# Neighbourhood attention: keys split 112 and 64 in place of 88 and 88, with the two tails of 64 in one block

## What was changed

The first 112 keys of each query tile make one block (the transpose takes 128 columns, of which 112 are used), and the last 64 keys of both tiles share one block of 128 partitions: tile 0 on partitions 0 to 63, tile 1 on 64 to 127. So a unit's turned probabilities take 3 x 128 columns of 128 partitions in place of 4 x 128 columns of 88. The turn of the 64 keys is a product with the identity as moving operand. The value products of the tails take 64 partitions each, and two waits order them against each other.

```diff
-KEY_HALF = KEYS // 2
+KEY_TAIL = 64
+KEY_HEAD = KEYS - KEY_TAIL
+PT_COLS = TPI * P + P
...
-        pt = view(23688, 4 * 512)[0:KEY_HALF].rearrange("p (r l) -> p r l", r=4)
-        vz_all = sb("vz_all", [P, 2048])
-        vz = vz_all[0:KEY_HALF].rearrange("p (u h c) -> p u h c", u=8, h=HEADS)
+        pt = view(23688, 4 * PT_COLS).rearrange("p (r l) -> p r l", r=4)
+        vz_all = sb("vz_all", [P, 6 * 256])
+        vz = vz_all[:].rearrange("p (u h c) -> p u h c", u=6, h=HEADS)
...
-            src, dst = bank(5 + u % 2)[0:KEY_HALF], pt[:, u % 4]
+            src, dst = bank(5 + u % 2)[:, 0:PT_COLS], pt[:, u % 4]
...
+                to = bank(0 if im else 5)
                 for t in of_image(im):
-                    for kb in range(2):
-                        k0 = im * SEQ + KEY_ROW0[t % 2] * SIDE + kb * KEY_HALF
-                        o = (2 * (t % TPI) + kb) * CH
-                        last = pe.matmul(bank(0 if im else 5)[0:KEY_HALF, o:o + CH], xt[:, k0:k0 + KEY_HALF], w_v[:], start=True, stop=True)
+                    w = t % TPI
+                    k0 = im * SEQ + KEY_ROW0[w] * SIDE
+                    pe.matmul(to[:, w * CH:w * CH + CH], xt[:, k0:k0 + P], w_v[:], start=True, stop=True)
+                for t in of_image(im):
+                    w = t % TPI
+                    k1 = im * SEQ + KEY_ROW0[w] * SIDE + KEY_HEAD
+                    last = pe.matmul(to[KEY_TAIL * w:KEY_TAIL * w + KEY_TAIL, TPI * CH:TPI * CH + CH], xt[:, k1:k1 + KEY_TAIL], w_v[:],
+                                     start=True, stop=True)
...
                     for w in range(TPI):
-                        for kb in range(2):
-                            o = (2 * w + kb) * P
-                            last = pe.transpose(bank(5 + u % 2)[0:KEY_HALF, o:o + P],
-                                                pr[:, (TPI * u + w) % 16, kb * KEY_HALF:(kb + 1) * KEY_HALF], ident)
+                        pe.transpose(bank(5 + u % 2)[:, w * P:w * P + P], pr[:, (TPI * u + w) % 16, 0:P], ident)
+                    for w in range(TPI):
+                        last = pe.matmul(bank(5 + u % 2)[KEY_TAIL * w:KEY_TAIL * w + KEY_TAIL, TPI * P:TPI * P + P],
+                                         pr[:, (TPI * u + w) % 16, KEY_HEAD:KEYS], ident, start=True, stop=True)
                     last.then_inc(pt_ps, 1)
...
                 for w in range(TPI):
                     for kb in range(2):
+                        if kb and w:
+                            pe.wait_ge(tail_value, v // 2 + 1)
+                        elif kb and v:
+                            pe.wait_ge(pv, v)
                         for n in range(2):
                             for i, h in enumerate(pair(v + n)[1]):
                                 o, c = 32 * (h % 4), HALF * (h // 4) + P * w
-                                last = pe.matmul(ps[o:o + 32, 7, c:c + P], vz[:, 2 * (TPI * im + w) + kb, h],
-                                                 pt[:, 2 * n + i, (2 * w + kb) * P:(2 * w + kb + 1) * P],
+                                keys, at_ = (slice(KEY_TAIL * w, KEY_TAIL * w + KEY_TAIL), TPI) if kb else (slice(0, KEY_HEAD), w)
+                                last = pe.matmul(ps[o:o + 32, 7, c:c + P], vz[keys, 3 * im + at_, h],
+                                                 pt[keys, 2 * n + i, at_ * P:at_ * P + P],
                                                  start=(kb == 0), stop=(kb == 1), skip_group_check=True)
+                    if w == 0:
+                        last.then_inc(tail_value, 1)
                 last.then_inc(pv, 2)
```

More of the change, by code:

```diff
@@ L335, in build @@
         qk_ps, v_ps, q_sb, k_sb, v_sb = (sem(n) for n in ("qk_ps", "v_ps", "q_sb", "k_sb", "v_sb"))
-        score, masked, negmax, prob, pt_ps, pt_sb, pv = (sem(n) for n in ("score", "masked", "negmax", "prob", "pt_ps", "pt_sb", "pv"))
+        score, masked, negmax, prob, pt_ps, tail_value, pv = (sem(n) for n in ("score", "masked", "negmax", "prob", "pt_ps", "tail_value", "pv"))
         inverse, normed, apr_ps = (sem(n) for n in ("inverse", "normed", "apr_ps"))
@@ L479, in _ @@
             pool.wait_ge(xp_ready, 1)
-            pool.memset(vz_all[0:KEY_HALF], 0.0).then_inc(zeroed, 1)
+            pool.memset(vz_all[:], 0.0).then_inc(zeroed, 1)
             pool.memset(xpp_all[:], 0.0).then_inc(zeroed, 1)
@@ L1789, in _ @@
             pr_b = row("pr_b").unsqueeze(1).to_broadcast([P, TPI, CH])
-            v_b = row("v_b")[0:KEY_HALF].unsqueeze(1).to_broadcast([KEY_HALF, 4, CH])
+            v_b = row("v_b").unsqueeze(1).to_broadcast([P, 3, CH])
             def with_bias(im):
@@ L1807, in values_biased @@
                 dve.wait_ge(zeroed, 2)
-                dve.tensor_tensor(vz[:, 4 * im:4 * im + 4, :, 0:HEAD_CH],
-                                  bank(0 if im else 5)[0:KEY_HALF, 0:HALF].rearrange("p (u h c) -> p u h c", u=4, h=HEADS),
+                dve.tensor_tensor(vz[:, 3 * im:3 * im + 3, :, 0:HEAD_CH],
+                                  bank(0 if im else 5)[:, 0:3 * CH].rearrange("p (u h c) -> p u h c", u=3, h=HEADS),
                                   v_b.rearrange("p u (h c) -> p u h c", h=HEADS), ALU.add).then_inc(v_sb, 1)
```

## The program it belongs to

```python
q, kk, v = (qkv[0], qkv[1], qkv[2])
k_nb = kk[:, :, ni][:, :, :, :, nj]
v_nb = v[:, :, ni][:, :, :, :, nj]
attn = jnp.einsum('bnijd,bniajcd->bnijac', q * scale, k_nb)
...
attn = jax.nn.softmax(attn.reshape(b, nh, h, w, k * k), axis=-1)
attn = attn.reshape(b, nh, h, w, k, k)
out = jnp.einsum('bnijac,bniajcd->bnijd', attn, v_nb)
out = out @ proj_w.T + proj_b
```

## Where the time went without the edit

| | before |
|---|---|
| median of three runs | 281.8 us (281.43 to 282.04) |
| profiled execution, its own time | 281.84 us |
| its span in the trace | 280.1 us |
| TensorE matmul busy | 261.5 us, 93% |
| VectorE busy | 222.8 us, 80% |
| ScalarE busy | 157.2 us, 56% |
| GpSimd busy | 128.8 us, 46% |
| granted TensorE clock | 1.00 |

### Its profile

The page is one execution under the profiler, slowest core; times in us unless marked ns, Lnnn a source line. Parts: engine busy times, 40 slices in busy tenths (PEclk is TensorE's granted clock), DMA queues, the critical chain, the costliest instruction groups (busy, mean ns, idle before and its releaser), DMA issues.

```text
span 280.1 us, 5082 instructions
## 1 busy us (share of the span) xinstructions
PE 261.5 (93%) x1804; PEld 137.4 (49%) x1817; DVE 222.8 (80%) x591; ACT 157.2 (56%) x355; POOL 128.8 (46%) x93
## 2 busy tenths in 40 slices
PE   7999999899999999899999899899999899999993
PEld 2442322232222465455556587655557554665661
DVE  3516999999999998998785987746778448899774
ACT  1337656456545654573776589775741658644450
POOL 4401799999999998644100255400010000000175
PEclk9999999999999999999999999999999999999999
DMA  5996000000000000000500000000000000000000
GB/s 150 297 384 239 2 0 0 4 0 1 0 4 0 0 2 0 2 0 7 221 0 2 1 4 0 2 2 0 1 4 0 2 0 1 2 0 2 1 0 19
DMA packets 5290, 9.50 MB, mean 34 GB/s; under 512 B 2721, under 2 KB 3425, under 8 KB 5010
## 3 DMA queue, kind: packets, MB, share of 16 engines
q1 hardware_dynamic: 5266, 9.19, 9.7%
HBM read 9.06 MB, written 0.13 MB: 33 GB/s over the span
## 4 chain that ended last, share of the span: by engine, by line
PE 47%; DVE 30%; issue 11%; ACT 5%; POOL 4%; DMA 1%; POOLq 0%; DVEq 0%; ACTq 0%
DVE arena L1589 12%; PE ps L1070 6%; PE ps L1055 6%; DVE arena L1552 4%; PE ps L985 3%; PE ps L829 3%; PE ps L1355 3%; PE ps L913 2%; PE ps L793 2%; PE ps L1310 2%; PE ps L1088 2%; PE ps L973 2%; ACT arena L675 2%; PE ps L907 2%; PE ps L1318 2%
## 5 line engine op out<-in xcount | busy, mean ns | idle before, releaser
L509 POOL TENSOR_TENSOR arena<-arena 128x1024 f32<-128x1024 f32 x31 | 72.4, 2356 | 11.7 <-DVE arena L1589 11.6
L1589 DVE TENSOR_TENSOR_SCAN arena<-ps,arena 128x1024 f32<-128x1024 f32 x32 | 72.5, 2280 | 0.6 <-ACT ps L631 0.5
L462 POOL TENSOR_TENSOR rstd<-ve,mhalf 128x2 f32<-128x2 f32 x14 | 9.9, 705 | 93.1 <-DVE ve L1467 85.6
L637 ACT ACTIVATE ps<-ps,aneg 128x510 f32<-128x510 f32 x48 | 29.7, 657 | 14.5 <-PE ps L913 14.4
L1552 DVE TENSOR_TENSOR arena<-ps,arena 128x1024 f32<-128x1024 f32 x26 | 31.2, 1202 | 0.7 <-PE ps L927 0.5
L675 ACT ACTIVATE arena<-ps,cols 128x256 f32<-128x256 f32 x64 | 25.6, 474 | 9.3 <-PE ps L1057 6.3
L913 PE MATMUL ps<-arena 32*128 32x510 f32 x96 | 27.5, 635 | 1.9 <-DVE arena L1552 1.2
L985 PE MATMUL ps<-idle 128*128 128x512 bf16 x97 | 26.5, 381 | 1.6 <-issue 1.4
L927 PE MATMUL ps<-arena 32*128 32x512 f32 x76 | 21.2, 634 | 0.0
L1055 PE MATMUL ps<-xt,arena 64*128 64x256 f32 x64 | 19.0, 407 | 1.6 <-ACT arena L675 1.5
L985 PEld LDWEIGHTS ps<-idle 128*128 128x128 bf16 x108 | 8.1, 99 | 23.5 <-issue 18.6
(11 more groups left out here) (213 smaller groups left out, 573.5 us busy)
## 6 DMA issues: line engine op xcount, KB each, us to landing
arena<-in_w SPq DMA_DIRECT2D x5, 512.0 KB, 5.7
bias<-in_rpb SPq DMA_DIRECT2D x1, 1408.0 KB, 8.5
w<-in_w SPq DMA_DIRECT2D x2, 512.0 KB, 6.2
arena<-in_w SPq DMA_DIRECT2D x1, 1024.0 KB, 11.4
arena<-in_w_conv SPq DMA_DIRECT2D x1, 576.0 KB, 3.8
w_bc<-in_w_bc SPq DMA_DIRECT2D x1, 512.0 KB, 6.1
c<-in_c SPq DMA_DIRECT2D x1, 336.0 KB, 5.3
arena<-in_spread SPq DMA_DIRECT2D x1, 256.0 KB, 6.3
```

Source lines behind the costliest of these rows:

```text
L509: pool.tensor_tensor(hc_of(i), states_of(i), token_row(i, 1), ALU.mult).then_inc(hc_done, 1)
L637: act.activation(a, a, ACT.Exp, scale=aneg[:, q:q + 1]).then_inc(exp_done, 1)
L1589: dve.tensor_tensor_scan(h, decay_banks(i).rearrange("p s l -> p (s l)"), h, 0.0, ALU.mult, ALU.add).then_inc(scan_done, 1)
```

## Timing with the edit

The kernel now needs 1.3% more time.

The changed kernel takes 285.52 us (median of four runs, 285.47 to 285.65) against 281.78 us for the kernel before: ratio 1.0132, 95% interval 1.0118 to 1.0146, so about 3.7 us slower. The profiled execution took 285.65 us with a span of 283.9 us; the granted clock is 0.998 in place of 1.000. The clock explains nothing: at 0.997, runs of the kernel before took 281.37 to 282.0 us.

What follows compares the result with a forecast made beforehand. The prediction took TensorE to set the pace in the attention stretch. Two periods 2.0 us, first two turns 0.6, next values and turn nothing, last turn and values 0.6: together 3.2 us slower, so 285.0 us, range 282.0 to 287.2.

Steps and rivals of the forecast that it cites:

- The 64-wide products of the turn cost what the transposes cost, by the stream: In a unit's turn on TensorE: two full-width transposes and two 64-wide two-pass products stream about as long as four transposes.
- A change of shape costs 0.14 us; three more in a turn, 0.42 us: In a pair's turn, now wide, narrow, wide, narrow: each change drains the array, about 0.14 us, 0.42 us for three.
- Three more changes in a value block, 0.42 us, and a wait for an earlier part: In a value block, now 112, 64, 112, 64 rows: 0.42 us more, and the last part waits for an earlier one.
- A period, from one value block's start to the next, grows by 1.0 us, two periods by 2.0: In the attention stretch: 1.26 us added per period less 0.29 us of idle filled, about 1.0 us; two periods, 2.0 us.
- The first two turns: 0.6 us: At the first two turns of probabilities: 0.84 us of shape changes less 0.22 us of idle, 0.6 us slower.
- The third value block and its turn fall into TensorE's wait for the normalised rows, so nothing: Values and turn after the two periods: their added time fits in TensorE's 1.08 us wait for normalised rows, adding nothing.
- The last turn and values: 0.6 us: At the last turn and value block: 0.84 us of shape changes less a shorter copy, about 0.6 us slower.
- strongest way to the other side: On TensorE: 64-wide products follow transposes without draining, value blocks overlap too; only shorter copies remain, 0.7 us, giving 281.1 us.
- the 0.17 us by columns: VectorE's copy of turned probabilities, 676 ns, shrinks from 512 to 384 columns and would save about 0.17 us, an estimate.

## Looking back

### Why the prediction was right

The main cause of the 3.7 us: TensorE sets the pace of the attention stretch, and it loses about 0.15 us at each step between a wide product (112 or 128) and one 64 wide. The split into 112 and 64 keys puts three more of these changes of shape into each of eight turns (the transposes of a pair of heads' probabilities) and three into each of four blocks of value products. A kernel that did the 64-key parts of both in the shape of their neighbours took 281.62 us, 1.0003 times the kernel before, against 1.0132 as changed. It left out tile 0's own tails and the two waits between value products, and kept the smaller copies. At 0.15 us, the 36 changes would be 5.4 us, an estimate; TensorE's waits for copies and for normalised rows shrank and took up part of it.

The two transposes of one piece took 0.22 us behind full-width products and 0.37 us behind 64-wide ones, so it is the width that costs, and not the step from a product to a transpose. The Trainium skill says in "TensorEngine Tiling (Array Packing)", Key Properties, that changing the tiling mode, and not just the tile, drains TensorE. The trace agrees in that the time is lost at these steps and the next weight load is held back there (0.17 to 0.20 us); that the array empties in this time, no run here shows apart.

Point by point:

- *The 64-wide products of the turn cost what the transposes cost, by the stream.* Right: with the narrow products of a pair grouped, the four took 0.59 us and the four transposes 0.58 us, one change of shape in each.
- *A change of shape costs 0.14 us; three more in a turn, 0.42 us.* Right, a little low: the turn behind the first value block went from 1.00 to 1.48 us, 0.16 us for each. With only the order changed, so that one change was left inside the turn, that turn took 1.17 us and the kernel 284.12 us; with the turn in one shape, 1.02 and 282.34 us.
- *Three more changes in a value block, 0.42 us, and a wait for an earlier part.* Right: 1.01 to 1.41 us, 0.13 us for each. The wait added nothing, since in the first block the weight loads of all four parts, with a wait or without, are held back the same 0.20 us. With the tails' products over all 128 partitions, the other tile's values at zero, a block took 1.01 us again and the kernel 284.46 us.
- *A period, from one value block's start to the next, grows by 1.0 us, two periods by 2.0.* Right in sum: 0.93 and 1.15, 2.08 us (5.05 us before, twice). The second also holds the attention output, whose full-width products now follow narrow ones.
- *The first two turns: 0.6 us.* Mis-sized: 0.88 us (from the first turn's start to the first value block 5.37 in place of 4.49 us). The projection of the values, left out of the sum, was also split into two shapes: from its start to the next turn 0.85 us in place of 0.68. The rest of the shortfall is in the turns.
- *The third value block and its turn fall into TensorE's wait for the normalised rows, so nothing.* Too low: 0.35 us (3.51 in place of 3.16 us from the block's start to the turn of those rows). The idle did shrink from 1.08 to 0.55 us, but the rows came later too. They start from the attention output; before, this was done while TensorE waited for a copy, and after the change it ends only as the value block begins, with VectorE waiting for it (0.47 us in the row below). From the addition of that output to the turn of the rows it is 3.39 us before and 3.40 after.
- *The last turn and values: 0.6 us.* Mis-sized: 1.03 us (4.87 in place of 3.84 us from the turn of the normalised rows to the end of the last block); the shorter copy, counted at 0.24 us, gave nothing back there, as TensorE did not wait for it there. The small product behind that turn also follows a 64-wide one now (0.55 in place of 0.44 us).

The timeline rows of TensorE that these stretches start and end with, before (L1210 is the turn, L1176 the projection of the values, L1226 the value products, L1055 what follows the last block):

```profile
161.87 1.04 PE L1210 MATMUL ps<-ident,arena 128*88 128x128 f32 x8
...
163.63 0.84 PE L1176 MATMUL ps<-w_v,xt 128*88 128x64 f32 x8
164.31 1.04 PE L1210 MATMUL ps<-ident,arena 128*88 128x128 f32 x8
...
176.46 1.08 PE L1226 MATMUL ps<-arena,vz_all 88*32 88x128 f32 x32 [0.30 <-DVE arena L364]
...
183.46 0.48 PE L1055 MATMUL ps<-xt,arena 64*128 64x256 f32 x1
```

After (L1215 starts the turn, L1178 and L1182 are the projection in its two shapes, L1057 follows the last block):

```profile
161.67 0.38 PE L1215 MATMUL ps<-ident,arena 128*128 128x128 f32 x2
...
163.89 0.66 PE L1178 MATMUL ps<-w_v,xt 128*128 128x64 f32 x4
164.48 0.34 PE L1182 MATMUL ps<-w_v,xt 128*64 128x64 f32 x4
164.74 0.44 PE L1215 MATMUL ps<-ident,arena 128*128 128x128 f32 x2
...
187.60 0.48 PE L1057 MATMUL ps<-xt,arena 64*128 64x256 f32 x1
```

VectorE's rows behind the 0.35 us of the third block, the addition of the attention output (L1148 before, L1150 after) in the two timelines, before and after:

```profile
176.23 0.27 DVE L1837 TENSOR_TENSOR x<-arena,ps 128x128 f32<-128x128 f32 x1
```

```profile
179.33 0.29 DVE L1851 TENSOR_TENSOR x<-arena,ps 128x128 f32<-128x128 f32 x1 [0.47 <-PE ps L1150]
```

The measured terms sum to 4.34 us where the prediction had 3.2. Some 0.3 us came back behind the last value block (from the first turn to the end of the trace: 122.23 in place of 118.23 us, 4.0 us), and the first turn began 0.2 us earlier in this trace, which leaves the 3.8 us between the two spans. So 285.0 us was forecast and 285.52 measured: the mechanism was right, three terms were small by 0.3 to 0.4 us each, and it is in part luck that the total came so near, since the 0.5 us that came back or began earlier were in no term.

The prediction's strongest way to the other side was that the changes of shape would cost nothing and only the shorter copies, up to 0.7 us, would remain. Both parts fell: the changes cost, and without them the kernel was not faster either (281.62 us against 281.5). A copy is 0.12 us shorter (676 to 556 ns), not the 0.17 us by columns, and a period was 0.11 us shorter with them, once the changes of shape were gone.

### What to carry to other kernels

Count the changes of product shape in TensorE's program order before splitting a contraction or an output unevenly: where TensorE had no gaps, each change cost about 0.15 us here, more than the 0.12 us that a copy a quarter shorter gave. Where narrow pieces can't be avoided, group those of one shape (0.31 us off a turn here, and 285.52 to 284.12 us for the kernel), or run them in the neighbours' shape with zeros in the unused rows (a value block went from 1.41 back to 1.01 us). Such a cost was seen in the starts of successive rows and in the weight loads' gaps by "issue", not in TensorE's busy share, which rose from 93% to 94%.

### What the runs showed of the hardware

- Products over 112 and over 128 partitions followed each other without this loss: the value block that mixes them took 1.01 us, as the block over 88 did. With parts of 112 and 64 it took 1.41 us.
- Two 64-wide float32 products, two passes each, took the 0.37 us of two full-width transposes of one pass, a change of shape ahead of each. Four records in the time of two: the two halves of the array ran side by side, which is read from these times and not seen in single records.
- A wait can hide behind a change of shape: a semaphore wait between value products that fell on one showed a gap of 0.20 us, no longer than the changes without a wait.
